# Moving the logits' transfers to another engine's queue, and two steps of the routing by one unit

## What was changed

The stores of the logits and both reloads move from SyncE's queue to ScalarE's. The load of the weights' first four tiles and of group 0's h, with the wait for the early routing ahead of them, move one quad later on SyncE, behind the load of the last x. In group 0 `choose_all`, `plan_groups` and `plan_slots` on VectorE move one unit forward, and `count` on TensorE does too. ScalarE keeps the last quad's logits (`keep_logits(QUADS - 1)`) earlier within unit 1.

```diff
 # SyncE
-                if q == EARLY_Q + 3:
-                    load_logits(EARLY)
                 if q >= 1:
                     store_h(q - 1)
-                if q >= 3:
-                    store_logits(q - 3)
...
-                if q == EARLY_Q + 8:
+                if q == EARLY_Q + 9:
                     sp.wait_ge(early_routed, 2)
...
             store_h(QUADS - 1)
-            store_logits(QUADS - 3)
-            store_logits(QUADS - 2)
...
-                    if first and u == RING:
-                        store_logits(QUADS - 1)
-                        load_logits(B)
 # ScalarE
+            def store_logits(q):
+
+                act.wait_ge(logits_done, q + 1)
+                act.dma_start(logits_park[:, 4 * C * q:4 * C * (q + 1)], logit_out[:, q % 2, :]).then_inc(logits_out[q % 2], 16)
+
+            def load_logits(n):
+
+                for par in range(2):
+                    act.wait_ge(logits_out[par], 16 * (n // 8))
+                act.dma_start(logits[0:n], logits_park.rearrange("e (b c) -> b e c", c=C)[0:n]).then_inc(s_logits, 16)
...
+                if q == EARLY_Q + 3:
+                    load_logits(EARLY)
+                if q >= 3:
+                    store_logits(q - 3)
...
             keep_logits(QUADS - 2)
+            store_logits(QUADS - 2)
...
+                    if first and u == 1:
+                        keep_logits(QUADS - 1)
                     if not (last and u + 3 >= UNITS):
                         split_w(g * UNITS + u + 3, g * 4 + (u + 3) // 4, (u + 3) % 4)
...
                     if first and u == 1:
-                        keep_logits(QUADS - 1)
+                        store_logits(QUADS - 1)
+                    if first and u == 2:
+                        load_logits(B)
 # VectorE
-                    if first and u == 5:
+                    if first and u == 4:
                         choose_all()
+                    if first and u == 6:
+                        plan_groups()
                     if first and u == 7:
-                        plan_groups()
+                        plan_slots()
                     if first and u == 8:
-                        plan_slots()
                         below_top()
 # TensorE
-                    if first and u == 7:
+                    if first and u == 6:
                         pe.wait_ge(pick_in, 2)
                         count(REST, B)
```

More of the change, by code:

```diff
@@ L213, in store_h @@
                              ht[:, q % 2].rearrange("p (b k) c -> p b (k c)", b=4)).then_inc(h_out[q % 2], 16)
[L215 to L222, removed]
             def copy_x(i):
```

## The computation

```python
out = lax.conv_general_dilated(x, weight, window_strides=(1,), padding=[(4, 4)],
                               dimension_numbers=('NCH', 'OIH', 'NCH'), feature_group_count=4)
h = out + (c @ c_weight.T)[:, :, None] + bias[None, :, None]
...
text_strength = jnp.mean(jnp.abs(h[:, vision_len:, :]), axis=(1, 2), keepdims=True)
vision_strength = jnp.mean(jnp.abs(h[:, :vision_len, :]), axis=(1, 2), keepdims=True)
router_input = jnp.concatenate([h, broadcast(text_strength / (vision_strength + 1e-08))], axis=-1)
gate_scores = jax.nn.softmax(router_input @ gate_w + gate_b, axis=-1)
top_val, top_idx = jax.lax.top_k(gate_scores, 2)
top_val = top_val / (jnp.sum(top_val, axis=-1, keepdims=True) + 1e-08)
pre = jnp.einsum('bsd,edf->ebsf', h, w1) + b1[:, None, None, :]
act = jnp.stack([tanh(pre[0]), gelu(pre[1]), silu(pre[2])])
expert_out = jnp.einsum('ebsf,efd->ebsd', act, w2) + b2[:, None, None, :]
for i in range(2):
    j = top_idx[:, 0, i]
    moe_out = moe_out + top_val[..., i:i + 1] * expert_out[j, batch_idx]
return x + moe_out
```

## Where the time went without the edit

| what | value |
|---|---|
| time, median of 3 runs | 1661.71 us |
| the profiled execution's own time | 1660.52 us |
| its span | 1658.8 us |
| TensorE (PE) busy | 1627.4 us, 98% |
| VectorE (DVE) busy | 1225.4 us, 74% |
| ScalarE (ACT) busy | 983.8 us, 59% |
| GpSimd (POOL) busy | 179.1 us, 11% |
| mean granted clock of TensorE | 0.994 |

### Its profile

One profiled execution on the slowest core, in us unless ns is written; L12 is line 12 of the kernel. 1 busy time (PEld: TensorE's weight loads), 2 busy tenths in 40 slices (PEclk: granted clock), 3 DMA queues, 4 the chain that ended last, 5 costly groups with the idle time before them and its releaser, 6 DMA issues.

```text
span 1658.8 us, 27445 instructions
## 1 busy us (share of the span) xinstructions
PE 1627.4 (98%) x8320; PEld 1444.8 (87%) x8320; DVE 1225.4 (74%) x1673; ACT 983.8 (59%) x1487; POOL 179.1 (11%) x129
## 2 busy tenths in 40 slices
PE   7999899999999999999999999999999999999998
PEld 5777879889899898898998988989989899898887
DVE  6897688677686686776867768668677686686886
ACT  5767537557465475564755746647557466475664
POOL 6567420000000000000000000000000000000000
PEclk9999899999999999999999999999999999999999
DMA  7975888557576575665755746657557566575875
GB/s 252 374 286 212 312 313 265 174 193 211 182 214 190 179 235 164 203 199 183 215 178 188 236 161 211 196 181 229 166 195 214 183 204 196 182 216 171 268 234 165
DMA packets 110936, 353.82 MB, mean 213 GB/s; under 512 B 14672, under 2 KB 14896, under 8 KB 110640
## 3 DMA queue, kind: packets, MB, share of 16 engines
q1 hardware_dynamic: 109856, 352.47, 65.8%
q10 hardware_dynamic: 1040, 0.88, 0.2%
HBM read 298.67 MB, written 71.40 MB: 223 GB/s over the span
## 4 chain that ended last, share of the span: by engine, by line
PE 88%; DVE 6%; DMA 2%; ACT 1%; issue 1%; SPq 1%; POOL 1%; ACTq 0%; DVEq 0%
PE bank L1035 43%; PE bank L1023 41%; PE bank L932 2%; DVE ht L598 1%; DVE hg_lo_odd L604 1%; DMA w_raw<-in_w_dram 1%; DVE w_lo L604 1%; DMA h_park<-ht 1%; POOL x_lo L352 1%; PE bank L948 1%; DVE mix L862 0%; DVE w_lo L829 0%; DVE mix L866 0%; PE bank L937 0%; SPq L195 0%
## 5 line engine op out<-in xcount | busy, mean ns | idle before, releaser
L485 ACT ACTIVATE w_hi<-w_raw 128x1024 fp32r<-128x1024 f32 x368 | 390.6, 1062 | 397.5 <-PE bank L1035 368.7
L829 DVE TENSOR_TENSOR w_lo<-w_raw,w_hi 128x1024 fp32r<-128x1024 f32 x360 | 439.0, 1221 | 198.2 <-ACT w_hi L485 197.7
L1023 PE MATMUL bank<-h_hi,w_hi 128*128 128x384 f32 (+1 forms) x1472 | 484.3, 329 | 4.3 <-ACT ge L527 3.2
L1023 PE MATMUL bank<-h_lo,w_hi 128*128 128x384 f32 (+1 forms) x1472 | 483.5, 328 | 0.0
L1023 PE MATMUL bank<-h_hi,w_lo 128*128 128x384 f32 (+1 forms) x1472 | 483.5, 328 | 0.0
L1035 PE MATMUL bank<-w_hi,act_hi 128*128 128x512 f32 x1056 | 418.2, 396 | 0.5 <-DVE w_lo L829 0.5
L1035 PE MATMUL bank<-w_hi,act_lo 128*128 128x512 f32 x1056 | 417.8, 396 | 0.0
L1035 PE MATMUL bank<-w_lo,act_hi 128*128 128x512 f32 x1056 | 417.8, 396 | 0.0
L1023 PEld LDWEIGHTS bank<-h_hi,w_hi 128*128 128x128 f32 x1472 | 278.4, 189 | 6.3 <-issue 4.0
L1023 PEld LDWEIGHTS bank<-h_lo,w_hi 128*128 128x128 f32 x1472 | 278.4, 189 | 1.0
L1023 PEld LDWEIGHTS bank<-h_hi,w_lo 128*128 128x128 f32 x1472 | 278.3, 189 | 0.0
(11 more groups left out here) (180 smaller groups left out, 1210.7 us busy)
## 6 DMA issues: line engine op xcount, KB each, us to landing
w_raw<-in_w_dram SPq DMA_DIRECT2D x368, 512.0 KB, 4.0
h_raw<-h_park SPq DMA_DIRECT2D x132, 256.0 KB, 2.9
out_dram<-acc SPq DMA_DIRECT2D x128, 256.0 KB, 2.9
acc<-out_dram SPq DMA_DIRECT2D x126, 256.0 KB, 3.6
x_raw<-in_xs_dram SPq DMA_DIRECT2D x32, 516.0 KB, 8.8
h_park<-ht SPq DMA_DIRECT2D x16, 1024.0 KB, 6.1
h_park<-zeros SPq DMA_DIRECT2D x6, 256.0 KB, 7.6
out_dram<-zeros SPq DMA_DIRECT2D x6, 256.0 KB, 8.1
```

The source lines that it names most:

```text
L485: act.activation(w_hi[:, r, :], w_raw[:, r, :], ACT.Copy).then_inc(w_hi_done, 1)
L829: dve.tensor_tensor(w_lo[:, r, :], w_raw[:, r, :], w_hi[:, r, :].bitcast(f32), ALU.subtract).then_inc(w_lo_done, 1)
L1023: last = pe.matmul(bank[L1_BANK + u % 2][:, 0:size(g) * C], a[:, w, k * P:(k + 1) * P], b[:, 0:size(g), k * C:(k + 1) * C], start=(k + i = ...
```

## Expected

The prediction took TensorE, busy 98% of the span, to bound the kernel, with some 19 us at stake between 20 and 290 us. Its terms, 4 + 5 + 2 + 3 - 1 = 13 us, gave 1649 us (1643 to 1655).

## Measured

Change in run time: -0.55%.

The changed kernel took 1652.33 us (1651.34 to 1655.06), the kernel before beside it 1661.52 us (1660.19 to 1663.18), six runs each. The ratio is 0.9945, with a 95% interval from 0.9934 to 0.9956: 9.2 us or 0.55% faster. The profiled execution took 1652.93 us, with a span of 1651.2 us.

What follows compares the result with a forecast made beforehand.

Steps and rivals of the forecast that it cites:

- ScalarE's functions: TensorE's 3.2 us wait in group 0 for ScalarE, itself waiting for unit 5's weights, goes with the logits: 5 us won.
- The last x: TensorE's 3.5 us wait for the last quad's x and its slow stretch come back nearly whole: 4 us won.
- `count`'s input: TensorE's 3.0 us wait shrinks only because VectorE has no weights to split in that unit: 2 us of 5 won.
- The slots' rows: TensorE's 2.7 us wait shrinks, the rows being ready one unit sooner: 3 us of 4.5 won.
- ScalarE's 18 issues: ScalarE pays for 18 issues but has slack: 1 us taken off the gain.
- The strongest way to the other side: ScalarE's waits and issues pace the convolution: 16 us lost, about 1669 us; chance 0.04 for slower by over 0.2%.

## Afterwards

### Why the prediction was right, and where one of its steps was wrong

The prediction gave 1649 us (1643 to 1655); measured were 1652.33. The main cause is SyncE's queue. Before, the store of the last quad's logits and their reload stood in it ahead of unit 5's weights, which went out at 170.12 us; ScalarE waited 7.1 us for them and held TensorE for 3.2 us, with a slow stretch of 1.7 us behind. With the logits on ScalarE's queue the same weights went out at 157.78 us and that wait vanished. With the queues changed alone the kernel took 1656.66 us where the kernel before took 1662.17: 5.5 us (3.3 to 6.8 by the interval) of the whole gain of 9.2 us.

- **ScalarE's functions: right.** The prediction said that TensorE's wait for ScalarE would go with the logits out of SyncE's queue, for 5 us. The wait of 3.2 us and its slow stretch are gone, 4.9 us by the windows (4 us each at 0.87 and 0.71 lose 1.7 us). The idea that queued transfers wait behind a blocked head is what paid.
- **The last x: the mechanism was right, the size was off.** The prediction gave 4 us to issuing the last x a quad sooner. The load went out 12.4 us sooner, but the loads of group 0's h had moved behind the store of quad 12 and came 6.7 us later (126.87 instead of 120.17 us). The prediction said that this would eat some of ScalarE's slack; it ate all of it. ScalarE waited 4.9 us for h, so the split of the last x came late. TensorE's wait shrank from 3.5 to 2.5 us, and its slow stretch stayed; a wait of 1.0 us for GpSimd's split of group 0's first weights went as well, and one of 0.8 us for the split of h came at group 1. With the loads of h put back ahead of the last x the kernel took 1653.97 us (ratio 0.9954 against 0.9945): about 1.5 us for this term by the ratios, 0.4 by the profiled spans. With x sent ahead of the wait and h left where it was, ScalarE's wait for h went away and TensorE's for x fell to 0.4 us, 1650.68 us in all.
- **`count`'s input: more than forecast, in part by luck.** The prediction gave 2 us of 5, because VectorE splits no weights in the unit that `choose_all` moves to. The wait fell only from 3.0 to 1.8 us, but after 1.8 us the clock stayed at 1.00, where after 3.0 us two windows of 4 us at 0.50 and 0.65 had lost 3.4 us (the prediction had priced that stretch at 1.8); together 4.6 us. Of these, 1.7 us is luck: with the queues changed alone, and with only the routing put back, the wait was 1.8 us as well, and there a slow stretch of 1.7 us followed. The reason given is not what set the wait, since with the queues alone it fell as far while `choose_all` stood in its old unit. In the changed kernel `choose_all` itself stood 4.0 us waiting for its reload; with the reload sooner, `count`'s wait was 0.4 and 0.7 us.
- **The slots' rows: wrong.** The prediction gave 3 us of 4.5, because "the slots' rows are ready one unit sooner". This is the step that failed. The wait for them grew from 2.7 to 3.5 us, and the slow stretch behind it from 1.7 to 3.4 us, 2.5 us lost where 3 were forecast to be won. From `count` on, VectorE does one serial chain: the mixings, the splits of weights, the plan of the groups, the plan of the slots. It took 18.9 us before and 21.1 us after. It holds three mixings and both plans either way; the 2.2 us are two tiny steps of the slots' plan, of 0.15 us each before, that took 2.32 and 0.98 us while GpSimd's splits ran, less one such step (0.96 us) that was long before. Four units of TensorE, with `count`, at full clock take 21.07 - 3.5 = 17.5 us, and the difference is the wait. Before, the slow clock behind `count`'s wait stretched TensorE's three units by 3.4 us and hid part of the chain; with that slow stretch gone, the chain shows. A late reload doesn't set this wait: with the reload faster, by moving two copies or by splitting it, `choose_all` waited 0 and 0.5 us instead of 4.0, and the rows still came 21.1 us after `count` with a wait of 3.6 us. No run made the chain itself shorter; that VectorE was idle for only one wait of 0.6 us in it is read from the trace.
- **ScalarE's 18 issues: nothing to be seen.** The prediction took off 1 us for them. Most stores' issues took 0.26 us, and TensorE waits for no function of ScalarE. The strongest way to the other side, ScalarE pacing the convolution, did not come: between 40 and 80 us TensorE is busy throughout, as before.

`count` and the rows are two ends of one chain, and taken together they won something by the traces: waits and slow stretches at both cost 3.0 + 3.4 + 2.7 + 1.7 = 10.8 us before and 1.8 + 3.5 + 3.4 = 8.7 us after, 2.1 us where 5 were forecast, the 1.7 us of luck with the clock included. With the queues changed alone they cost 10.9 us. With only the routing put back the kernel took 1653.74 us, ratio 0.9953 against 0.9945, 1.3 us more.

The terms given were 4 + 5 + 2 + 3 - 1 = 13 us. The traces show about 1 + 5 + 4.6 - 2.5, which is 8, close to the 7.6 us between the two profiled spans. So only one of the terms came out as it was forecast. The time fell inside the range because the range was 6 us wide to either side and because `count`'s term gave more while the rows' term had the wrong sign; that is luck as much as insight.

What stays open: the last x's and the routing's parts, 1.5 and 1.3 us by the ratios, are smaller than the intervals of the runs that left them out (about plus or minus 3 us), so their sizes are not shown by the times. The run with the queues alone also had ScalarE keep the last logits earlier within unit 1, and no run takes that apart. By the trace before, ScalarE was free to keep them at 164.4 instead of 166.87 us, so by an estimate this piece alone would have brought unit 5's weights forward by about 2.5 us of the 12.3.

### What to carry to other kernels

A transfer that waits for something late holds all that stand behind it in its queue. Look for a queue whose head waits for another engine while prefetches stand behind, and move that head to the queue of the engine that makes its data. When a step is moved ahead by one unit, measure the serial chain from it to its consumer, and look what its steps then run beside: here the chain grew by 2.2 us as two tiny steps ran long beside another engine's split. A load moved forward in one queue pushes others back; ask what the ones pushed back were feeding.

### What the runs showed of the hardware

The same reload of 96 KB landed 2.6 us after its issue in the kernel before, into quiet DMA engines, and 11.5 us after it from ScalarE's queue, among the copies and weights of SyncE's; the store ahead of it, 6 KB, took 5.3 us instead of 1.2. With two copies of 1 MB moved away it landed in 2.9 us. So a queue of its own saved the waiting in line but gave no share of its own in the engines. The Trainium skill says so in "DMA: Bandwidth & Descriptors", section "Issuing engines are not separate DMA queues": transfers started by any engine run on the same 16 DMA engines and interleave. The landing times agree. So do those of the first reload (24 KB), which was issued at about 72 us into busy engines in both kernels (DMA share 1.05 and 1.04 from 68 to 72 us): 3.7 us from SyncE's queue, where it stood ahead of a store of h, and 9.3 us from ScalarE's, where that store of 1 MB had gone out just before it.

Tiny VectorE steps grew long beside GpSimd's splits: a step on 64x3 elements took 1.75 us instead of 0.21, which ate most of the 2.9 us that the faster reload had given, and another took 2.32 us instead of 0.15 in the plan of the slots, which made the chain to the rows longer. The Trainium skill, "Trainium Architecture — The Big Picture", section "What this means for kernel authors", has VectorE and GpSimd share a port pair under an exclusive lock. The traces show the stretch in the time of the split, and the same step at 0.15 us with the routing put back, where GpSimd was not splitting beside it; no run here moved the split alone, so the cause is argued and not shown.

A wait cost more than its length. Between 120 and 290 us of all eight kernels, after TensorE waits of 1.5 us and less the granted clock stayed at 1.00. After waits of 1.8 to 2.1 us it went either way: the changed kernel had 1.00 in the window behind its 1.8 us and 0.70 behind its 2.0 us, while the kernel with the routing put back had 0.75 and 0.83 behind 1.8 us and 1.00 behind 2.1 us. After waits of 2.6 us and more it always fell, to between 0.50 and 0.74 for a window of 4 us, a mix of the levels of 1.2 and 2.4 GHz. Each slow stretch cost either 1.7 or 3.4 us on top of the wait, never something between. One stretch more or less is thus as large as the differences between these kernels, and which of the middling waits the clock followed is a part of them that is not work.
